# Two layers of a recurrent block: mixing products in two row tiles, and the mixing vector moved from a matmul row to VectorE

### Which function is being tuned?

```python
xa = _ln(x, ln1_w, ln1_b)
sx = concatenate([state[:, 1:2] - xa[:, :1], xa[:, :-1] - xa[:, 1:]], axis=1)
xxx = tanh((xa + sx * maa_x) @ maa_w1).reshape(b, l, 5, DM)
xxx = einsum('blfd,fde->blfe', xxx, maa_w2)               # mixing products
xm = xa[:, :, None] + sx[:, :, None] * (maa_stack + xxx)  # maa_stack: mixing vector
xk, xw, xv, xr, xg = (xm[:, :, j] for j in range(5))
w = exp(-exp(time_decay + tanh(xw @ td_w1) @ td_w2))      # decay, second product: @ td_w2
r, k, v, g = xr @ Wr.T, xk @ Wk.T, xv @ Wv.T, silu(xg @ Wg.T)
# scan over the tokens, a 16 x 16 state for each head:
#   out = r . (u * k v + s);  s = k v + w * s
# normalisation of out by head, x1 = x + (out * g) @ Wo.T, then a feed-forward part
```

### What was edited?

The mixing products have two factors: the 32 rows of tanh output for one of the five inputs, and maa_w2. Before, three inputs lay in the 96 rows of one set, and a product used all 128 rows: zeros for the other inputs, and a row of ones for the mixing vector. Now a set holds two inputs twice, in rows 0 to 63 and in rows 64 to 127; there are three sets instead of two. A product is two row tiles of 64: the upper makes chunks 0 and 1 in one PSUM bank, the lower makes chunks 2 and 3 in the other. The second decay product is split in the same way, with td_w1's columns given twice. VectorE adds the mixing vector as a column operand, so that mix_mul becomes four instructions. The lists of the orders of all engines are new.

```diff
-                for m in range(2):
+                for m in range(SETS):
                     for c in range(CH):
-                        mm = nc.tensor.matmul(ps_m[0:ROWS, 0, m * N:(m + 1) * N], w1[:, c, m * ROWS:(m + 1) * ROWS], cols(xx, c),
+                        mm = nc.tensor.matmul(ps_m[:, m // 2, (m % 2) * N:(m % 2 + 1) * N], w1[:, c, m * P:(m + 1) * P], cols(xx, c),
                                               start=(c == 0), stop=(c == CH - 1))
...
-                for m in range(CH):
-                    mm = nc.tensor.matmul(chunk(ps_m, m), w2[:, j, m * P:(m + 1) * P],
-                                          lor[:, (j // 3) * N:(j // 3 + 1) * N], start=True, stop=True)
+                for m in range(2):
+                    for g in range(2):
+                        rows = slice(g * ROWT, (g + 1) * ROWT)
+                        mm = nc.tensor.matmul(chunk(ps_m, 2 * g + m), w2[rows, j, m * P:(m + 1) * P],
+                                              lor[rows, (j // 2) * N:(j // 2 + 1) * N], start=True, stop=True)
...
-                    mm = nc.tensor.matmul(ps_x[0:DD, 0, 0:N], td1[:, c, :], cols(xm[0], c), start=(c == 0), stop=(c == CH - 1))
+                    mm = nc.tensor.matmul(ps_x[:, 0, 0:N], td1[:, c, :], cols(xm[0], c), start=(c == 0), stop=(c == CH - 1))
...
-                    for m in range(2 * h, 2 * h + 2):
-                        mm = nc.tensor.matmul(chunk(ps_x, m), td2[0:DD, m * P:(m + 1) * P], tdt, start=True, stop=True)
-                    mm.then_inc(w_done, 1)
+                for m in range(2):
+                    for h in range(2):
+                        rows = slice(h * DD, (h + 1) * DD)
+                        mm = nc.tensor.matmul(chunk(ps_x, 2 * h + m), td2[rows, m * P:(m + 1) * P], tdt[rows, :], start=True, stop=True)
+                        if m:
+                            mm.then_inc(w_done, 1)
...
-                tt(pair(xm[n % 2]), halves(ps_m), pair(sx), ALU.mult).then_inc(mix_read, 1)
+                dve.wait_ge(pa_in, 16 * (layer(s) + 1))
+                for c in range(CH):
+                    ins = stt(out=cols(xm[n % 2], c), in0=chunk(ps_m, c), scalar=pa[:, MAA + ORDER[n], c:c + 1], in1=cols(sx, c),
+                              op0=ALU.add, op1=ALU.mult)
+                ins.then_inc(mix_read, 1)
...
-                act_on(lor[0:ROWS, :], ps_m[0:ROWS, 0, 0:2 * N], ACT.Tanh).then_inc(lora_act, 1)
+                act_on(lor[:, 0:2 * N], ps_m[:, 0, 0:2 * N], ACT.Tanh)
+                act_on(lor[:, 2 * N:3 * N], ps_m[:, 1, 0:N], ACT.Tanh).then_inc(lora_act, 1)
```

More of the change, by code:

```diff
@@ L42 @@
 DM, DD, MIX = 32, 64, 5
-ROWS = 3 * DM
+SETS, ROWT = 3, 2 * DM
 ORDER = (1, 0, 2, 3, 4)
-LN1_W, LN1_B, MAA_X, DECAY = range(4)
+LN1_W, LN1_B, MAA_X, DECAY, MAA = range(5)
 GN_W, GN_B = range(2)
@@ L131, in rwkv_kernel @@
         usel = u_flat[:, :].rearrange("p (q n m) -> p q n m", q=CH, n=BTH)
[L132 to L135, removed]
+        LW1, LW2 = 0, CH * SETS * P
+        LTD1 = LW2 + MIX * E // 2
+        LTD2 = LTD1 + CH * P
+        lora = sb("lora", P, LTD2 + E // 2)
         w1 = lora[:, LW1:LW2].rearrange("p (c n) -> p c n", c=CH)
@@ L421, in opening @@
             def opening():
+                do(weights, 0, 5)
                 do(load_x, 0)
+                do(load_s0, 0)
+                do(load_wc, 0, 3)
+                do(load_pa, 0)
+                do(weights, 0, 7)
                 do(load_att, 0)
+                do(load_con, 0)
+                do(load_wa, 0, 2)
+                do(weights, 0, 6)
+                do(load_lora, 0)
                 do(load_wa, 0, 0)
[L426 to L429, removed]
+                do(load_x, 1)
                 do(load_wa, 0, 1)
[L431 to L434, removed]
                 do(load_wa, 0, 3)
-                do(load_u, 0)
                 do(load_v, 0, 0)
-                do(load_pc, 0)
                 do(load_v, 0, 1)
                 do(load_v, 0, 2)
+                do(load_att, 1)
                 do(load_v, 0, 3)
                 do(load_v, 0, 4)
+                do(load_wc, 0, 2)
                 do(load_x, 2)
+                do(load_att, 2)
+                do(load_u, 0)
                 do(load_v, 0, 5)
-                do(load_wc, 0, 3)
                 do(load_v, 0, 6)
@@ L448, in opening @@
                 do(load_v, 0, 8)
+                do(load_v, 0, 9)
+                do(weights, 0, 9)
+                do(load_v, 0, 10)
+                do(load_v, 0, 11)
+                do(load_v, 0, 12)
+                do(load_v_bh, 0)
+                do(load_v, 0, 13)
+                do(load_wc, 0, 1)
+                do(load_v, 0, 14)
+                do(load_pg, 0)
+                do(load_s0, 1)
+                do(load_v, 0, 15)
+                do(load_v, 1, 0)
+                do(load_att, 3)
@@ L449, in opening @@
                 do(weights, 0, 3)
                 do(load_wc, 0, 0)
[L451 to L455, removed]
-            def slot(s):
[L459 to L472, removed]
+                do(load_pc, 0)
@@ L473, in slot @@
+                do(weights, 0, 8)
+            def slot(s):
                 do(load_v, s, 1)
+                do(load_v_bh, s)
+                do(load_v, s, 2)
+                do(load_v, s, 3)
+                do(weights, s - 1, 12)
                 do(load_x, s + 2)
[L475 to L480, removed]
                 do(load_v, s, 4)
@@ L482, in slot @@
                 do(load_v, s, 5)
-                do(weights, s - 1, 12)
+                do(load_v, s, 6)
+                do(weights, s - 1, 10)
                 do(weights, s - 1, 14)
-                do(load_v, s, 6)
-                do(load_v_bh, s)
+                do(load_ffn, s - 1)
                 do(load_v, s, 7)
-                do(weights, s - 1, 9)
                 do(load_v, s, 8)
+                do(load_gate, s - 1)
+                do(store_o, s - 1)
+                do(load_v, s, 9)
@@ L490, in slot @@
+                do(load_o, s - 1)
                 do(weights, s, 3)
-                do(load_v, s, 9)
-                do(weights, s - 1, 8)
-                do(load_gate, s - 1)
-            def closing():
[L497 to L511, removed]
+                do(load_v, s, 10)
@@ new lines, in slot @@
+                do(load_v, s, 11)
+                do(load_v, s, 12)
+                do(store_x, s - 2)
+                do(weights, s, 5)
+                do(load_residual, s - 1)
+                do(load_v, s, 13)
+                do(weights, s, 8)
+                do(load_v, s, 14)
+                do(load_v, s, 15)
+                do(weights, s, 6)
+                do(load_v, s + 1, 0)
+                do(load_s0, s + 1)
+                do(weights, s, 7)
+                do(weights, s, 9)
@@ L512, in closing @@
+                do(load_att, s + 3)
+            def closing():
+                do(weights, 14, 6)
                 do(load_v, 14, 1)
+                do(load_v_bh, 14)
                 do(load_v, 14, 2)
+                do(load_ffn, 13)
                 do(load_v, 14, 3)
-                do(load_ffn, 13)
-                do(weights, 14, 8)
                 do(load_v, 14, 4)
+                do(weights, 14, 10)
                 do(load_v, 14, 5)
                 do(load_v, 14, 6)
+                do(weights, 14, 5)
@@ L525, in closing @@
                 do(load_v, 14, 10)
-                do(load_gate, 13)
                 do(store_o, 13)
-                do(weights, 14, 12)
-                do(weights, 13, 10)
                 do(load_v, 14, 11)
-                do(load_s0, 15)
-                do(weights, 14, 6)
-                do(weights, 13, 9)
+                do(weights, 14, 8)
                 do(load_o, 13)
                 do(load_v, 14, 12)
+                do(load_gate, 13)
+                do(load_v, 14, 13)
+                do(weights, 13, 14)
                 do(store_x, 12)
-                do(load_v, 14, 13)
+                do(load_s0, 15)
+                do(load_v, 14, 14)
                 do(load_residual, 13)
-                do(load_v, 14, 14)
                 do(load_v, 14, 15)
@@ L546, in closing @@
                 do(load_v, 15, 5)
+                do(load_v, 15, 6)
+                do(store_o, 14)
+                do(weights, 13, 10)
+                do(load_v, 15, 7)
+                do(load_o, 14)
+                do(load_v, 15, 8)
                 do(load_gate, 14)
-                do(load_v, 15, 6)
-                do(load_v, 15, 7)
-                do(load_v, 15, 8)
+                do(weights, 14, 7)
+                do(load_ffn, 14)
+                do(weights, 13, 12)
+                do(load_v, 15, 9)
                 do(load_v_bh, 15)
[L552 to L555, removed]
                 do(load_v, 15, 10)
-                do(load_o, 14)
                 do(load_v, 15, 11)
+                do(store_x, 13)
                 do(load_v, 15, 12)
+                do(load_residual, 14)
                 do(load_v, 15, 13)
```

(223 more changed lines are left out.)

141 lines of the change are left out of this document (51 added, 90 removed).

### What did one profiled run look like?

The page is one execution under the profiler, slowest core; times in us unless marked ns, Lnnn a source line. Parts: engine busy times, 40 slices in busy tenths (PEclk is TensorE's granted clock), DMA queues, the critical chain, the costliest instruction groups (busy, mean ns, idle before and its releaser), DMA issues. The chain is left out here.

```text
span 1354.0 us, 20358 instructions
## 1 busy us (share of the span) xinstructions
PE 1255.8 (93%) x7360; PEld 921.2 (68%) x7360; DVE 1238.5 (91%) x1059; ACT 668.2 (49%) x1331; POOL 689.9 (51%) x516
## 2 busy tenths in 40 slices
PE   4999699999999999999999999999999998997766
PEld 3988567686867777676777868677776856674423
DVE  3599999999999999899999999999999998999921
ACT  2433354554646355364646545463555545344443
POOL 0365565655555555555555565555556555566400
PEclk9999799999999999999999999999999998998788
DMA  6486564746456474965647566664646554566310
GB/s 227 127 254 158 152 175 123 192 123 182 131 147 184 135 195 124 276 192 146 188 135 199 162 193 169 180 171 142 185 107 190 139 151 127 159 174 176 93 55 14
DMA packets 256661, 215.06 MB, mean 159 GB/s; under 512 B 107185, under 2 KB 240433, under 8 KB 254257
## 3 DMA queue, kind: packets, MB, share of 16 engines
q1 hardware_dynamic: 204336, 191.75, 50.1%
q10 hardware_dynamic: 52224, 22.02, 6.3%
HBM read 176.99 MB, written 36.70 MB: 158 GB/s over the span
## 5 line engine op out<-in xcount | busy, mean ns | idle before, releaser
L605 POOL TENSOR_TENSOR ring<-key,v_rep 128x888 f32<-128x888 f32 x256 | 545.3, 2130 | 7.9 <-DMA v_rep<-v_chan 7.8
L965 DVE TENSOR_TENSOR_SCAN ring<-ps_d,ring 128x896 f32<-128x896 f32 x256 | 515.5, 2014 | 2.0 <-POOL ring L605 2.0
L603 POOL COPY ring<-s 128x8 f32<-128x8 f32 x256 | 156.0, 609 | 577.1 <-DVE ring L972 472.1
L972 DVE TENSOR_TENSOR ring<-ring,rec 128x896 f32<-128x896 f32 x256 | 286.9, 1121 | 5.2 <-ACT rec L1312 2.3
L675 PE MATMUL ps_m<-lor,lora 128*128 128x224 f32 x640 | 143.9, 369 | 14.2 <-ACT lor L1312 8.0
L675 PEld LDWEIGHTS ps_m<-lor,lora 128*128 128x128 f32 x640 | 118.1, 193 | 37.7 <-ACT lor L1312 15.7
L723 PE MATMUL ps_w<-ring,con 128*32 128x224 f32 x2048 | 121.8, 361 | 14.1 <-DVE ring L972 13.9
L635 PE MATMUL ps_x<-w_o,o_ch 128*112 128x512 f32 x256 | 116.1, 607 | 5.1 <-DVE o_ch L1020 5.1
L626 PE MATMUL ps_x<-xk,w_fk 128*128 128x224 f32 x512 | 104.4, 364 | 13.0 <-DVE xk L1030 13.0
L635 PE MATMUL ps_x<-w_fv,kk 128*112 128x512 f32 x256 | 112.7, 593 | 3.2 <-ACT kk L1312 3.2
L1312 ACT ACT_TABLE_LOAD x81 | 103.9, 1283 | 19.4 <-PE ps_x L635 6.8
(11 more groups left out here) (80 smaller groups left out, 1579.8 us busy)
## 6 DMA issues: line engine op xcount, KB each, us to landing
v_rep<-v_chan SPq DMA_DIRECT2D x1024, 112.0 KB, 2.7
v_chan<-v_x ACTq DMA_DIRECT2D x16, 448.0 KB, 4.8
v_head<-v_x ACTq DMA_DIRECT2D x32, 224.0 KB, 7.0
v_bh<-v_head SPq DMA_DIRECT2D x16, 448.0 KB, 3.7
g_mid<-gate ACTq DMA_DIRECT2D x16, 448.0 KB, 3.0
gate<-g_mid SPq DMA_DIRECT2D x16, 448.0 KB, 3.6
o_head<-o_bh SPq DMA_DIRECT2D x16, 448.0 KB, 3.1
o_ch<-o_head SPq DMA_DIRECT2D x16, 448.0 KB, 4.0
```

Of the source, the lines that this page charges most:

```text
L603: nc.gpsimd.tensor_copy(tile_of(i)[:, :, :, 0], s0[p][:, :, b, jp * PAIR:(jp + 1) * PAIR]).then_inc(kv_done, 1)
L605: nc.gpsimd.tensor_tensor(tile_of(i)[:, :, :, 1:T], over_pair(key[p], b, 0, T - 1), v_rep[:, n % VRING].rearrange("p q (j t) -> p q j t", ...
L965: nc.vector.tensor_tensor_scan(state, decay, state, 0.0, ALU.mult, ALU.add).then_inc(scanned, 1)
L972: tt(tile_of(i), tile_of(i), over_pair(rec[parity(s)], i // PER_SEQ, 0, T), ALU.mult).then_inc(read_done, 1)
```

### What were the times without the change?

| | |
|---|---|
| median of 3 runs (lowest, highest) | 1359.72 us (1359.62, 1362.1) |
| profiled execution, its span | 1355.83 us, 1354.0 us |
| TensorE matmul busy | 1255.8 us (93%), 7360 instructions |
| VectorE busy | 1238.5 us (91%), 1059 instructions |
| ScalarE busy | 668.2 us (49%) |
| GpSimd busy | 689.9 us (51%) |
| mean granted TensorE clock | 0.977 |

### Faster or slower?

The edit cost 1.7% of the run time.

| | before | after |
|---|---|---|
| median | 1359.67 us | 1382.74 us |
| profiled execution, its span | 1355.83, 1354.0 us | 1382.3, 1380.5 us |
| TensorE matmul busy | 1255.8 us | 1233.2 us |
| VectorE busy, instructions | 1238.5 us, 1059 | 1271.4 us, 1298 |
| VectorE idle (span less busy) | 115.5 us | 109.1 us |

The ratio after to before is 1.017, with a 95% interval of 1.015 to 1.019: 23 us slower. The engine that was made lighter is lighter, the engine that was made heavier is heavier, and the time went with the second.

What follows compares the result with a forecast made beforehand. The prediction took VectorE and TensorE as both full in the middle, 79.47 and 79.44 of 80 us, the time following the larger sum. 1359.7 + 12 (multiply) + 2 (start) - 7 (waits) = 1367 us, 8 in 10 between 1350 and 1377.

Steps and rivals of the forecast that it cites:

- the price of the multiply: VectorE's multiply of the mixing products, cut from one instruction into four: three cuts in each of 80, 12 us more.
- The mechanism: In the middle of the kernel VectorE is full, so all 12 us of the longer multiply lie on it.
- TensorE's relief brings only waits: TensorE gets about 59 us less work net, which brings only the waits that it caused.
- Waits won back less the start: On VectorE: 7 us back from the multiply's waits and the new orders, about 2 us lost at the start.
- a later start: Start: about 2 us lost, a megabyte of weights queued ahead of the low-rank table and a longer low-rank product.
- The new orders as the way to the other side: Orders close idle time at layer change and near end, all 13.3 us of waits go: about 1350 us; faster 0.29.
- The end of the kernel: The last 54 us, 8.64 of VectorE, are the chain of the last step, left alone by the change.

### Why was the prediction wrong, and where it was right?

It forecast slower, 1367 us in 1350 to 1377; 1382.7 us were measured. The main cause is the multiply on VectorE. It became four instructions of 224 columns, each with a column operand for the mixing vector, and VectorE has next to no idle time in the middle of the kernel (79.47 of 80 us busy before, 79.80 after). With the multiply as one instruction again (the mixing vector left out), and all else changed, the kernel took 1343.1 us, beside 1360.2 for the kernel before: the four instructions are worth 39.6 us, and the rest of the change is 17 us faster than the kernel before. The forecast had 12 and 5 us in these places, so its second error hid a part of the first: with the multiply at its measured price its sum would have been 1389 us.

**The step that failed: the price of the multiply, 12 us, measured 34.1.** It was worked out from the centring instruction, also a scalar_tensor_tensor from PSUM, which at two halves for one whole came to 50 ns for each cut of an instruction in two. A cut measured 65 ns: with the four instructions kept and the column replaced by the constant 0.0, the group took 100.9 us against 85.4 for the plain multiplication in one piece. That is 15.5 us, near the 12. The rest is the column operand, which the centring instruction doesn't have (its scalar is a constant) and which was not priced at all: 434 ns against 375, 59 ns in each of 320 instructions, 19.2 us. One instruction of 896 columns with a column took 1127 ns, 59 more than the plain multiplication. The mechanism, that all of it lies on the full engine, was right with the new orders, where the kernel paid even more, 39.6 us; with the orders of before the same four instructions cost it 17. The term was mis-sized by a factor of almost three. The Trainium skill, page "VectorE: DVE Perf Modes", section "The TRN2 errata", states that a VectorE instruction that reads SBUF, as this multiply does for sx, pays a fixed extra cost each time, so that many small tiles pay it many times; the 65 ns for a cut agree in kind.

**TensorE's relief brings only waits: right.** An engine made lighter was to bring only the waits that it caused. About 59 us less were forecast and the three groups of TensorE that changed lost 48.8 (the engine as a whole 22.6): mixing products 143.9 to 83.2 us, second decay product 28.4 to 16.4, low-rank product 53.6 up to 77.5. With the row tiles alone (the orders of before, one multiply, the mixing vector left out) the kernel took 1364.1 us against 1361.9 before, a ratio of 1.001 (0.999 to 1.004): nothing that can be measured.

**Waits won back less the start, 5 us net: near in sum, not in origin.** The forecast took 7 us back, from the multiply's waits and the new orders, and gave 2 to a later start. VectorE's idle time over the whole span fell by 6.4 us, from 115.5 to 109.1. But the multiply's own waits grew, from 13.3 to 21.1 us; what fell is elsewhere, most of all the idle time ahead of the reciprocal of the first layer norm, 11.4 to 1.7 us. So the size was luck in part. The start grew by 6.3 us (the first reduction that sums up a step came at 137.5 instead of 131.2 us), not by 2. With one multiply it came at 133.1, 1.9 later, so that 4.4 us of it are the multiply again. The 1.9 agree with the forecast 2, its reason only in half: the low-rank product does take longer (6.80 instead of 5.69 us in the first step), but it began at 16.99 instead of 16.64 us, both times when VectorE had made its input, so the weights queued ahead of its table hardly held it. What follows was late for another reason too: ScalarE took the product's tanh 1.70 us after its end, behind a piece of the next layer norm and a table load, where before it took it at once.

TensorE's clock added to the start. Between 28 and 36 us the granted clock was 0.50 of full speed, the lower of its two levels, 1.2 and 2.4 GHz, and 1.00 in the kernel before; in the 4 us ahead of that the engine had been busy for 1.03 us, 2.52 in the kernel before. Two mixing products there took 1.86 us, where one at full clock takes 1.03. Over the first 60 us the clock was 0.91, with one multiply too, 0.94 with the row tiles in the orders of before, and 1.00 with the four instructions alone, so it goes with the lighter products and the new orders, not with the multiply.

**The new orders as the way to the other side: half right.** The strongest rival was that they close idle time around the layer change and near the end, that the multiply's waits all go, and that the kernel takes 1350 us. The waits grew, as said. The orders do win time, but most of it elsewhere. With row tiles and one multiply they took the kernel from 1364.1 to 1343.1 us, and the two profiled executions, 24.7 us apart, show where: 9.9 us are reads on VectorE (the multiplications behind the scans), 288.2 to 278.3 us, 6.0 us the adds of the mixing (93.2 to 87.2), and some 9 us idle time. The reads were long where a GpSimd product was running as they began, and in the new orders they hardly meet one. Beside the four instructions the same orders bring nothing (1381.9 us with the orders of before, 1382.7 with the new ones). In the orders of before the longer multiply had filled part of the collisions already (reads 281.1 us instead of 288.2, adds 86.9 instead of 93.2). And in the new orders it leads to others: the token difference sx takes 1395 instead of 1085 ns on average and the x1 sum 1405 instead of 1290, 6.8 us in 16 steps, because three sx and one x1 sum began just behind a GpSimd product and took 2.74 to 3.08 us.

**The end of the kernel: right.** It was to stay as it was. From the last reduction that sums up a step it takes 73.6 us, 73.5 before.

### What carries over to other kernels?

Moving work from a TensorE row that costs nothing (the row of ones was in the product anyway) to an instruction on the full engine has to be paid in that engine's instructions. Count them, and price the instruction in the form that it will have: same operand kinds, a column where it has a column. When a table gets a new reader, look at what its next load now waits for, and at what stands behind that load in its queue; here that was worth 11 to 13 us in orders that did not allow for it.

### What was not expected of the hardware?

- A column operand adds 59 ns to a scalar_tensor_tensor on VectorE: for 224 columns 434 ns against 375 with a constant, for 896 columns 1127 ns against 1068 of a tensor_tensor.
- Row tiles of 64 that write two banks ran side by side: 130 ns of busy time a matmul instead of 225 (83.2 and 143.9 us for 640), though each takes 380 ns.
- A longer instruction on a full engine can cost less than its own time where it keeps the next one out of a collision with another engine: in the old orders 34.7 us of instructions cost 17 us by the medians, and 8.0 us of the difference are reads that no longer met a GpSimd product.
